# Own tiles and input pieces moved by transfers over all 128 partitions, and own slots of one tile

### What is the reference?

```python
def reference(x, adj, u, W, b):
    x_drop = x * (u >= 0.1) / 0.9
    x = layernorm(x + adj @ x_drop)                 # layer 0
    a = adj + eye(8192)
    d = sum(a, axis=1) ** -0.5                      # inf becomes 0
    out = maximum((d[:, None] * a * d[None, :]) @ (x @ W + b), 0)
    return layernorm(x + out)                       # layer 1
```

### What was edited?

An own slot holds one tile instead of two, and there are ten slots instead of five, each with its semaphore. The on-chip space is the same. An own tile goes in as one transfer over 128 partitions (512 KB), where a chunk of two went in as four over 32 partitions (256 KB each). Packets stay 4 KB. The pieces of u and x are cut by runs of tiles instead of by quarters of the partitions, so that each of their transfers also covers 128 partitions. The second piece, and the own row of x, are placed by chunk number, and a chunk is now one tile: the second piece goes after own tile 3 instead of after own tile 7. The transfers of `adj_own_own` were over 128 partitions already, and are now eight of 512 KB instead of four of 1 MB.

```diff
-CHUNK = 2
-CHUNK_SLOTS = 5
+CHUNK = 1
+CHUNK_SLOTS = 10
...
         def own_tile_in(t):
             c = t // CHUNK
-            return chunk_in[c % CHUNK_SLOTS], 16 * QUARTERS * (c // CHUNK_SLOTS + 1)
+            return chunk_in[c % CHUNK_SLOTS], 16 * CHUNK * (c // CHUNK_SLOTS + 1)
...
             def piece(e):
 
-                runs = KT // PARTS // QUARTERS
-                for a in range(QUARTERS):
-                    here = slice(Q * a, Q * (a + 1))
-                    tiles = slice(KT // PARTS * e + runs * a, KT // PARTS * e + runs * (a + 1))
-                    for at, source, arrived in ((2 * e, u_tiles, u_in[e]), (2 * e + 1, x_tiles, x_in[e])):
-                        sp.dma_start(staged[here, at, :].rearrange("k (r n) -> k r n", r=QUARTERS),
-                                     source[:, tiles, :].rearrange("(r k) t d -> k r (t d)", k=Q)).then_inc(arrived, 16)
+                for at, source, arrived in ((2 * e, u_tiles, u_in[e]), (2 * e + 1, x_tiles, x_in[e])):
+                    pieces = source.rearrange("(r k) (e a t) d -> e r a k (t d)", k=Q, e=PARTS, a=QUARTERS)
+                    to = staged[:, at, :].rearrange("p (r n) -> p r n", r=QUARTERS)
+                    for r in range(QUARTERS):
+                        sp.dma_start(to[:, r, :], pieces[e, r]).then_inc(arrived, 16)
...
                 if c < CHUNKS:
                     e, b = divmod(c * CHUNK, NB)
-                    for a in range(QUARTERS):
-                        sp.dma_start(slot[Q * a:Q * (a + 1), :, :], tiles_by_run[e, a, b:b + CHUNK, :, :].rearrange("b k r -> k b r")
-                                     ).then_inc(chunk_in[c % CHUNK_SLOTS], 16)
+                    for k in range(CHUNK):
+                        sp.dma_start(slot[:, k, :], tiles_by_run[e, :, b + k, :, :]).then_inc(chunk_in[c % CHUNK_SLOTS], 16)
                 else:
                     sp.dma_start(slot, adj_own_own[:, (c - CHUNKS) * CHUNK:(c - CHUNKS + 1) * CHUNK, :]
-                                 ).then_inc(chunk_in[c % CHUNK_SLOTS], 16 * QUARTERS)
+                                 ).then_inc(chunk_in[c % CHUNK_SLOTS], 16 * CHUNK)
```

### What did one profiled run look like?

One profiled execution on the slowest core, in us unless ns is written; L12 is line 12 of the kernel. 1 busy time (PEld: TensorE's weight loads), 2 busy tenths in 40 slices (PEclk: granted clock), 3 DMA queues, 4 the chain that ended last, 5 costly groups with the idle time before them and its releaser, 6 DMA issues.

```text
span 415.0 us, 3779 instructions; the slowest of 8 cores (402.5 to 415.0 us)
## 1 busy us (share of the span) xinstructions
PE 240.2 (58%) x1304; PEld 115.0 (28%) x1304; DVE 184.9 (45%) x383; ACT 78.1 (19%) x138; POOL 131.0 (32%) x156
## 2 busy tenths in 40 slices
PE   0071286326926665953955292795965966757951
PEld 0020031003403211511521150352433533524520
DVE  0220621363331473346054336569577293349124
ACT  3042243223220632230153322030000000000000
POOL 4000046150251146222025422117537067342001
PEclk9998558665965958785796596595695989575955
DMA  8999999999999999999999999999999559965000
GB/s 179 213 219 214 222 220 257 267 266 258 263 265 253 263 265 265 265 269 264 267 264 265 271 261 278 336 354 317 336 337 268 219 145 292 336 206 156 0 0 25
DMA packets 29738, 99.81 MB, mean 241 GB/s; under 512 B 4562, under 2 KB 4818, under 8 KB 29202
## 3 DMA queue, kind: packets, MB, share of 16 engines
q0 software_dynamic: 15936, 57.02, 47.5%
q1 hardware_dynamic: 13778, 42.49, 41.9%
HBM read 99.24 MB, written 0.26 MB: 240 GB/s over the span
## 4 chain that ended last, share of the span: by engine, by line
DMA 51%; PE 13%; DVE 10%; issue 8%; another core or an unknown queue 8%; SPq 6%; POOL 2%; POOLq 0%; ACT 0%; DVEq 0%
DMA gathered_rows<-adj_part,list_of_quarters 47%; PE acc_groups L392 11%; DVE turned_rows L587 5%; DMA own_chunks<-adj_own 5%; SPq L328 4%; SPq L341 2%; PE acc_own L379 1%; POOL powered L916 1%; POOL gathered_rows L882 1%; PE end_z L423 0%; DVE in_tile L645 0%; DVE squares_and_eps L725 0%; POOLq L163 0%; DVE rsum L717 0%
## 5 line engine op out<-in xcount | busy, mean ns | idle before, releaser
L587 DVE STREAM_TRANSPOSE turned_rows<-gathered_rows 128x1024 f32<-128x1024 f32 x96 | 115.5, 1229 | 130.3 <-DMA gathered_rows<-adj_part,list_of_quarters 114.6
L882 POOL DMA_INDIRECT gathered_rows<-adj_part,list_of_quarters x96 | 91.8, 956 | 226.6 <-DVE turned_rows L587 129.8
L392 PE MATMUL acc_groups<-turned_rows,rhs_layer 128*64 128x256 f32 x768 | 114.4, 463 | 47.8 <-DVE turned_rows L587 42.3
L379 PE MATMUL acc_own<-own_chunks,rhs_layer 128*64 128x512 f32 x256 | 77.9, 736 | 46.1 <-DVE rhs_layer L576 23.5
L392 PEld LDWEIGHTS acc_groups<-turned_rows,rhs_layer 128*64 128x64 f32 x768 | 67.7, 169 | 99.0 <-DVE turned_rows L587 51.9
L528 ACT ACTIVATE x_own<-own_chunks 128x1024 bf16<-128x1024 f32 x64 | 67.6, 1056 | 145.2 <-DMA own_chunks<-adj_own 142.0
L379 PEld LDWEIGHTS acc_own<-own_chunks,rhs_layer 128*64 128x64 f32 x256 | 19.0, 161 | 77.5 <-issue 49.6
L535 ACT ACTIVATE acc_sb<-acc_groups 128x256 f32<-128x256 f32 x6 | 2.3, 383 | 169.3 <-PE acc_groups L392 130.8
L410 PE MATMUL small<-in_list,in_tile 128*128 128x112 bf16 (+4 forms) x64 | 6.2, 230 | 43.1 <-DVE in_list L650 43.1
L449 PE MATMUL acc_layer<-adj_late,hd_listed 128*64 128x512 f32 x48 | 19.6, 938 | 16.6 <-DVE hd_listed L752 16.6
L916 POOL TENSOR_TENSOR powered<-to_power,minus_half 128x4 f32<-128x4 f32 (+1 forms) x8 | 10.0, 1248 | 33.2 <-DVE to_power L727 33.1
(11 more groups left out here) (100 smaller groups left out, 105.5 us busy)
## 6 DMA issues: line engine op xcount, KB each, us to landing
own_chunks<-adj_own SPq DMA_DIRECT2D x128, 256.0 KB
own_chunks<-adj_own_own SPq DMA_DIRECT2D x4, 1024.0 KB
turned_rows<-u_tiles SPq DMA_DIRECT2D x8, 256.0 KB, 15.9
turned_rows<-x_tiles SPq DMA_DIRECT2D x8, 256.0 KB, 15.8
gathered_rows<-adj_part,list_of_quarters POOLq DMA_INDIRECT x96
x_own<-x_own SPq DMA_DIRECT2D x1, 256.0 KB, 7.5
out<-x_own SPq DMA_DIRECT2D x2, 128.0 KB, 1.8
x_listed<-x_rows,list POOLq DMA_INDIRECT x12
```

The costliest lines, as they stand in the source:

```text
L379: last = nc.tensor.matmul(acc_own[half * D:(half + 1) * D, :], rhs0[:, t, :], own_tile(t)[:, half * HALF:(half + 1) * HALF], start=(t == 0 ...
L392: last = nc.tensor.matmul(acc_groups[g % 2][half * D:(half + 1) * D, 0:GROUP], rhs0[:, NB * e + i, :], turned[:, u % TURN_SLOTS, i, :], st ...
L587: nc.vector.transpose(turned[:, u % TURN_SLOTS, :, Q * q:Q * (q + 1)], ring[:, m % RING, :].rearrange("p (b j) -> p b j", j=Q)).then_inc(t ...
L882: nc.gpsimd.indirect_dma_start(out=ring[:, m % RING, :], out_offset=None, in_=rows, in_offset=bass.IndirectOffsetOnAxis(ap=idx_quarter[:, ...
```

### How long did it take before?

| | us |
|---|---|
| three runs | 413.95, 418.28, 417.7 (median 417.7) |
| the profiled execution, its own time | 417.4 |
| its span, slowest core (core 2) | 415.0 |
| spans of the eight cores | 402.5 to 415.0 |
| mean granted TensorE clock, by core | 0.743 to 0.770 of full speed |

### What did the forecast say?

It took DMA packet cost to bound the kernel until about 260 us. Savings of 50 us on own tiles and 6 on pieces, less 6 for waits, gave 417.7 - 50 = 368; it predicted 367 us, 350 to 388.

### What happened to the run time?

Slower: a run takes 51.3% more time than it did.

The changed kernel takes 630.25 us (median of 4 runs, 628.5 to 631.78) against 417.44 us before (413.95 to 418.28): a ratio of 1.513, 95% interval 1.505 to 1.522. It takes half as long again, 213 us more.

What follows compares the result with a forecast made beforehand.

Steps and rivals of the forecast that it cites:

- The step that failed: Own stage: 128-partition transfers cut an own tile from 2.37 to 1.59 us of all engines, 50 us over 64 tiles.
- the pieces were to save 6 us: Pieces of u and x, 4.2 MB in all: 12.8 us over 128 partitions against 19.0 before.
- The bound before: Until about 260 us the DMA engines bound the kernel by packet cost, not bytes: 221 GB/s at share 1.04.
- the price of 1.59 us: DMA time of all engines for a 512 KB transfer over 128 partitions, taken from gathers and own square at 329 GB/s.
- TensorE did not become the bound there: Mixed stage: TensorE, 2.4 us of a step shrinking from 4.0 to about 3.2, comes near to bounding; 6 us taken off.
- The 32 partitions as the cause of the old price: Own tiles: 32 partitions, not source rows, make them dear, since gathers also read 4 KB rows but write over 128 partitions.
- The end: Waits behind 325 us and the last 17.02 us of products stay, hanging on gathers already over 128 partitions.
- The forecast's way to a slower time: Own tiles: eight cores reading consecutive rows cause 221 GB/s, which stays; 419 us; slower by over 1% given 0.02.

### Why was the prediction wrong?

**The main cause.** Each transfer of an own tile or of a piece of u or x runs on 4 of the core's 16 DMA engines. The view of its source begins with a dimension of size 4, the four quarters of a tile; before the change each transfer's view began with 32 rows. Alone, own tiles then move at 104 GB/s with a DMA share of 0.26, 5.0 us a tile where the rate before gives 2.37, and the own stage ends 213.9 us later (492.4 against 278.5 us). With the tiles read from a copy in which the 128 rows of a tile are one dimension, and the pieces of u and x transferred as before the change, the kernel took 374.0 us; with the same copy, one unused row behind each 32 so that the 4 stays in front, 620.9 us. With 16 or 8 runs of rows in front the share was full or 0.51, and the kernel took 403.75 or 464.7 us.

**The step that failed** was "The change makes own tiles and pieces 128-partition transfers. Each own tile should save 0.78 us of DMA time". That put a tile at 1.59 us of all engines, and it measured 5.0 us on four; the pieces were to save 6 us and cost 10. I priced a transfer by where it writes and took it for granted that all 16 engines would carry it, as they carry the gathers. The diff showed otherwise: `tiles_by_run[e, :, b + k, :, :]` is `[4, 32, 1024]`. The Trainium skill states the rule on the page "DMA: Bandwidth & Descriptors" (section "Why a DMA increments its semaphore by 16 and not by 1"), and this case's packets agree: 1920 fewer under 512 B, as if each transfer leaves one on each engine that it uses. Of these 960 are what 80 transfers on 4 engines instead of 16 leave out; the other 960 come from 60 fewer transfers, counted at 16 each.

**The bound before** was read rightly: the DMA engines, by the price of a packet and not by bytes. Once own tiles ran over 128 partitions on 16 engines, from adjoining rows, a tile alone took 1.6 us (524/323), the mixed stage, where own tiles and gathers share the engines, rose from 262 to 320 GB/s and the kernel went to 374.0 us with the pieces left as 32-partition transfers. That is a saving of 45 us, by the ratio of 0.897 about 43, where the forecast had 50 for tiles and pieces together. So the price of 1.59 us was right for 16 engines and adjoining rows, and only for these. TensorE did not become the bound there: the DMA share stayed at 0.99 in the mixed stage, though TensorE's products of gathered rows rose from 11% to 23% of the chain of waits.

**The 32 partitions as the cause of the old price** were only half right. The same 128-partition transfers, on 16 engines but from 16 runs 2 MB apart, moved own tiles at 251 GB/s, against 323 from adjoining rows; the kernel took 403.75 us. So how the source is laid out counts as well. The slots count too: with one-tile slots and 32-partition transfers of 32 adjoining rows the mixed stage already moved 281 GB/s instead of 262, as much as with 128 partitions from the 16 far runs. In the old kernel each transfer read 64 adjoining rows, but the four transfers of a chunk read places 4 MB apart. How much of its 221 GB/s is the partitions, how much the places and how much the size of a transfer was not isolated.

**The mixed stage of the changed kernel** fits four loaded engines in the main. As an estimate: for a tile and a gathered batch each of the four has 32 own packets of 5.0/32 = 0.156 us and 8 gathered ones of about 0.2 us, 6.6 us. Measured, from the row sum at 101.38 us to the last at 490.3, the 53 steps have a mean of 7.3 us and run from 5.0 to 13.6 us; the rest is not explained. The other twelve engines carry gathers alone and are idle in between, as the share of 0.49 to 0.53 shows.

**The end** was read rightly: from the end of the own stage to the end of the span it was 136.5 us before and 135.0 after, and the forecast left it as it was.

**The forecast's way to a slower time** was the wrong one. It had the rate stay at 221 GB/s because of the source rows, at 419 us, and gave any loss over 1% a chance of 0.02. It asked whether the transfers would get faster, and not how many engines they would run on. The slots do not explain the loss (411.5 us with them alone, ratio 0.988), nor does the distance of the four runs (620.9 us near, 620.1 far, both with the old pieces), and the pieces are 10 us of the 213.

### What carries over to other kernels?

Before merging transfers issued from the sync queue, write down the shape of each side's view as it is passed: here a source that led with 4, 8 or 16 ran on that many engines, though each transfer wrote 128 partitions. When the natural view leads with a small number, lay the array out so that the long dimension leads and the rows adjoin; here that, with the pieces left as they were, turned a loss of 213 us into a gain of 43. In a trace, two signs show engines left out: a DMA share near a simple fraction while such transfers run alone (0.26, 0.51), and fewer small packets than 16 for each transfer. Where all 16 engines worked but slowly, the share was full and the rate low (1.04 at 221 and at 251 GB/s).

### What did the hardware show that was not expected?

- An engine that works among few is faster: 4 engines moved 104 GB/s, 26 each, 8 moved 187, 23 each, and 16 moved 323, about 20 each, all with 4 KB packets to 128 partitions (the 8 from places 4 MB apart). Writing to 32 partitions, 16 engines had 13.8 each.
- Distance in the source cost nothing with 4 engines (105 GB/s with runs 132 KB or 4 MB apart), but with 16 engines 16 runs 2 MB apart gave 251 instead of the 323 GB/s of adjoining rows, and 30 us in the kernel. The Trainium skill's page "DMA: Bandwidth & Descriptors", section "Latency and other measured facts", reports a falling rate for rows at large power-of-two distances in copies within device memory. The 251 GB/s agree in direction; near runs in a view of two dimensions were not tried on 16 engines, and the mechanism was not tested.
- The sync engine's issue of a transfer grew from a median of 0.43 us (256 KB on 16 engines) to 5.25 us (512 KB on 4 engines): the length of the issues is itself a sign.
- One-tile slots alone moved the mixed stage from 262 to 281 GB/s (80 to 160 us), with the same 32 partitions in each transfer, now 128 KB instead of 256 KB. The reason was not looked for.
